# Second norm shared with ScalarE, and slot tables built token tile innermost, in the routing of a transformer block

### Which function is being tuned?

```python
x = x + ga * attention(h)
h = _layernorm(x, axis=-1) * (1 + cb) + sb          # the second norm
logits = h @ gate_w.T                               # [4096, 8]
m, sel = jax.lax.top_k(logits, 2)
...
for e in range(E):                                  # 8 experts
    out = out + wte[:, e:e + 1] * ((_silu(h @ w1[e].T) * (h @ w3[e].T)) @ w2[e].T)
x = x + gb * out
```

### What does the change do?

The second norm was two VectorE operations for each token tile; now ScalarE does the subtraction of the mean and the product with the inverse root for each tile, with `shift` (minus mean times inverse root) as its bias, two sequences ahead, and VectorE does one product and one sum over a whole sequence of four tiles. The order of VectorE's list around it changes, and the loads of `x` go out on ScalarE's queue at the phase's start. The slot tables are built in four groups of 16 token tiles: VectorE writes the one-hot of the slot tile and its product with the token tile's number (plus one) with the token tile innermost, and ScalarE lays both out in rows, one of them times the partition's number. GpSimd has no part in it any more, the third table is gone (a slot is unused where the number is 0), and the matmuls have 144 columns for 216.

```diff
+        shift = sb("shift", [128, NT])
         norm, hT = sb("norm", [128, 2, TB, D]), sb("hT", [128, 2, L])
...
         ident_row = sb("ident_row", [128, NS])
-        row_part = sb("row_part", [128, 3 * NS])
+        row_part = sb("row_part", [128, 2 * NS])
         cmp = sb("cmp", [128, NS * E])
...
         h_done, trans_done = sem("h_done"), sem("trans_done")
+        shift_done, norm_done, scaled = sem("shift_done"), sem("norm_done"), sem("scaled")
         h_out = sem("h_out")
...
-        hot = [a[:].bitcast(BF16)[:, 0:NT * 3 * NS].rearrange("p (t s n) -> p t s n", s=3, n=NS) for a in (pv, recip)]
+        GROUP = 16
+        HOT = 2 * NS * GROUP
+        pieces_of = lambda a, k: a[:].bitcast(BF16)[:, HOT * k:HOT * (k + 1)]
+        hot = [pieces_of(a, k).rearrange("p (t s n) -> p t s n", s=2, t=GROUP) for a, k in ((pv, 0), (pv, 1), (pv, 2), (recip, 0))]
+        by_tile_hot = [pieces_of(recip, k).rearrange("p (s n t) -> p s n t", s=2, t=GROUP) for k in (1, 2)]
...
-            def load_x(i):
-                sp.dma_start(x1[:, NT // 2 * i:NT // 2 * (i + 1), :], io["x"][:, NT // 2 * i:NT // 2 * (i + 1), :]).then_inc(x_in[i], 16)
-
             def load_pv(b):
...
                 if b == 0:
-                    load_x(0)
                     for par in range(2):
                         sp.wait_ge(keep["sums_out"][par], 16 * (NB * G // 2))
                     sp.dma_start(den[late, :], heads[late, DK, :]).then_inc(den_in, 16)
-                if b == 2:
-                    load_x(1)
             for b in range(EARLY, NB):
...
             act.dma_start(bias_out[:], io["bias_out"].partition_broadcast(128)).then_inc(w_in, 16)
+            for i in range(2):
+                tiles = slice(NT // 2 * i, NT // 2 * (i + 1))
+                act.dma_start(x1[:, tiles, :], io["x"][:, tiles, :]).then_inc(x_in[i], 16)
             for part in range(3):
...
+            def normalize(b):
+                act.wait_ge(shift_done, b // 4 + 1)
+                if b >= 2:
+                    act.wait_ge(scaled, b - 1)
+                for t in range(TB):
+                    at = TB * b + t
+                    last = nc.scalar.activation(norm[:, b % 2, t, :], x1[:, at, :], ACT.Identity,
+                                                bias=shift[:, at:at + 1], scale=root[:, at:at + 1])
+                last.then_inc(norm_done, 1)
+
             square_root(0)
+            normalize(0)
+            normalize(1)
             for b in range(NB):
                 if b == 2:
                     square_root(1)
+                if b + 2 < NB:
+                    normalize(b + 2)
                 copy_hT(b)
...
                 high_parts(piece)
-            for k in range(2):
-                act.wait_ge(hot_done, k + 1)
-                nc.scalar.activation(hot[k][:, :, 1, :], hot[k][:, :, 2, :], ACT.Copy, scale=partition).then_inc(by_part_done, 1)
+            for i in range(4):
+                act.wait_ge(hot_done, i + 1)
+                nc.scalar.activation(hot[i][:, :, 1, :], by_tile_hot[i % 2][:, 0, :, :].rearrange("p n t -> p t n"), ACT.Copy,
+                                     scale=partition).then_inc(by_part_done, 1)
+                act.wait_ge(by_place_done, i + 1)
+                nc.scalar.activation(hot[i][:, :, 0, :], by_tile_hot[i % 2][:, 1, :, :].rearrange("p n t -> p t n"),
+                                     ACT.Copy).then_inc(by_part_done, 1)
             for i in range(2):
...
                 add_bias(b)
-            for k in range(2):
-                pool.wait_ge(hot_done, k + 1)
-                nc.gpsimd.tensor_tensor(hot[k][:, :, 0, :], hot[k][:, :, 2, :],
-                                        number_bf[:, NT * k:NT * (k + 1), None].broadcast_to([128, NT, NS]),
-                                        ALU.mult).then_inc(by_place_done, 1)
-
         @block.tensor
...
             for i in range(4):
-                pe.wait_ge(by_part_done, i // 2 + 1)
-                pe.wait_ge(by_place_done, i // 2 + 1)
                 pe.wait_ge(lanes_done, i + 1)
-                for j in range(16):
-                    a = 16 * i + j
-                    last = nc.tensor.matmul(inv_ps[:, 0:3 * NS], lanes[i][:, :, j], hot[a // NT][:, a % NT, :, :].rearrange("p s n -> p (s n)"),
-                                            start=i == 0 and j == 0, stop=i == 3 and j == 15)
+                pe.wait_ge(by_part_done, 2 * i + 2)
+                for j in range(GROUP):
+                    last = nc.tensor.matmul(inv_ps[:, 0:2 * NS], lanes[i][:, :, j], hot[i][:, j, :, :].rearrange("p s n -> p (s n)"),
+                                            start=i == 0 and j == 0, stop=i == 3 and j == GROUP - 1)
             last.then_inc(inv_done, 1)
...
                 newton_rstd(nc, step, root[:, half_of], var[:, half_of], half[:, half_of])
+                nc.vector.scalar_tensor_tensor(shift[:, half_of], mean_var[:, half_of, 0], -1.0, root[:, half_of],
+                                               ALU.mult, ALU.mult).then_inc(shift_done, 1)
             def second_norm(b):
-                for t in range(TB):
-                    at = TB * b + t
-                    last = nc.vector.scalar_tensor_tensor(norm[:, b % 2, t, :], x1[:, at, :], mean_var[:, at, 0:1],
-                                                          parts[:, P_CB, b, :], ALU.subtract, ALU.mult)
-                step(last)
-                for t in range(TB):
-                    at = TB * b + t
-                    last = nc.vector.scalar_tensor_tensor(h[:, at, :], norm[:, b % 2, t, :], root[:, at:at + 1],
-                                                          parts[:, P_SB, b, :], ALU.mult, ALU.add)
-                last.then_inc(h_done, 1)
+                tiles = slice(TB * b, TB * (b + 1))
+                across = lambda part: parts[:, part, b:b + 1, :].broadcast_to([128, TB, D])
+                dve.wait_ge(norm_done, b + 1)
+                nc.vector.tensor_tensor(h[:, tiles, :], norm[:, b % 2, :, :], across(P_CB), ALU.mult).then_inc(scaled, 1)
+                dve.wait_ge(scaled, b + 1)
+                nc.vector.tensor_tensor(h[:, tiles, :], h[:, tiles, :], across(P_SB), ALU.add).then_inc(h_done, 1)
...
             dve.wait_ge(parts_done, 4)
+            residual(5)
             second_norm(0)
-            residual(5)
+            residual(6)
             second_norm(1)
-            residual(6)
-            second_norm(2)
             residual(7)
             variance(1)
+            second_norm(2)
+            inverse_root(1)
             second_norm(3)
-            inverse_root(1)
             for b in range(4, NB):
...
-            def tile_one_hot(k):
-                nc.vector.tensor_tensor(hot[k][:, :, 2, :], number_bf[:, None, 0:NS].broadcast_to([128, NT, NS]),
-                                        tile_bf[:, NT * k:NT * (k + 1), None].broadcast_to([128, NT, NS]),
-                                        ALU.is_equal).then_inc(hot_done, 1)
-
-            tile_one_hot(0)
+            def tile_one_hot(i):
+                if i >= 2:
+                    dve.wait_ge(by_part_done, 2 * i - 2)
+                nc.vector.tensor_tensor(by_tile_hot[i % 2][:, 0, :, :], number_wide[:, 0:NS, :],
+                                        tile_bf[:, None, 16 * i:16 * i + 16].broadcast_to([128, NS, 16]), ALU.is_equal).then_inc(hot_done, 1)
+
+            def times_place(i):
+                dve.wait_ge(hot_done, i + 1)
+                nc.vector.tensor_tensor(by_tile_hot[i % 2][:, 1, :, :], by_tile_hot[i % 2][:, 0, :, :],
+                                        number_bf[:, None, 16 * i + 1:16 * i + 17].broadcast_to([128, NS, 16]), ALU.mult).then_inc(by_place_done, 1)
+
+            dve.wait_ge(wide_done, 1)
             dve.wait_ge(h_out, 16 * NB)
-            tile_one_hot(1)
-            dve.wait_ge(wide_done, 1)
-            lane_one_hot(0)
-            lane_one_hot(1)
-            lane_one_hot(2)
-            lane_one_hot(3)
+            for i in range(4):
+                tile_one_hot(i)
+                lane_one_hot(i)
+                times_place(i)
             step(tt(diff[0][:], logits[:], wide(top[0]), ALU.subtract))
...
             dve.wait_ge(inv_done, 1)
-            step(nc.vector.tensor_copy(row_part[:], inv_ps[:, 0:3 * NS]))
-            place_no, part_no, used = (row_part[:, NS * i:NS * (i + 1)] for i in range(3))
+            place_no, part_no = (row_part[:, NS * i:NS * (i + 1)] for i in range(2))
+            step(nc.vector.tensor_copy(row_part[:], inv_ps[:, 0:2 * NS]))
             step(nc.vector.scalar_tensor_tensor(ident_row[:], place_no, 128.0, part_no, ALU.mult, ALU.add))
-            step(ts(place_no, ident_row[:], float(T), -float(T), ALU.is_ge, ALU.mult))
-            step(tt(keep["src"][:], ident_row[:], place_no, ALU.add))
-            step(ts(used, used, -1.0, 1.0, ALU.mult, ALU.add))
-            step(tt(used, used, spare_row[:], ALU.mult))
-            step(tt(keep["dst"][:], ident_row[:], used, ALU.add))
```

(5 more changed lines are left out.)

### Where does the old version spend its time?

The page is one execution under the profiler, slowest core; times in us unless marked ns, Lnnn a source line. Parts: engine busy times, 40 slices in busy tenths (PEclk is TensorE's granted clock), DMA queues, the critical chain, the costliest instruction groups (busy, mean ns, idle before and its releaser), DMA issues. The chain is left out here.

```text
span 731.9 us, 15709 instructions
## 1 busy us (share of the span) xinstructions
PE 585.9 (80%) x4073; PEld 412.0 (56%) x4105; DVE 521.0 (71%) x1552; ACT 427.4 (58%) x765; POOL 373.7 (51%) x580
## 2 busy tenths in 40 slices
PE   3777999999999999999764560569999999999900
PEld 2443554555555555555363460548888888888800
DVE  6967877777777777777128998936666666666587
ACT  2562878778888888787720342235555555555532
POOL 5120655555555555555537000546666666666425
PEclk9995999999999999999996555589999999999965
DMA  5100222222222222223298910011111111112175
GB/s 151 27 5 22 59 71 75 72 76 76 76 76 70 77 70 76 74 76 86 77 255 216 320 59 0 0 30 44 48 48 43 47 43 47 43 47 46 31 202 151
DMA packets 52935, 56.99 MB, mean 78 GB/s; under 512 B 8480, under 2 KB 34592, under 8 KB 52896
## 3 DMA queue, kind: packets, MB, share of 16 engines
q1 hardware_dynamic: 47216, 45.96, 22.3%
q0 software_dynamic: 4672, 9.45, 4.5%
q10 hardware_dynamic: 1008, 1.11, 0.5%
HBM read 25.04 MB, written 17.56 MB: 58 GB/s over the span
## 5 line engine op out<-in xcount | busy, mean ns | idle before, releaser
L449 DVE CUSTOM_DVE_ANT_0 b_unused<-b_max_ps,b_above 128x512 f32<-128x512 f32 (+2 forms) x384 | 185.5, 512 | 68.9 <-PE b_max_ps L483 50.0
L647 POOL TENSOR_SCALAR_AFFINE_SELECT b_probs<-b_probs 128x256 f32<-128x256 f32 (+1 forms) x320 | 109.6, 362 | 139.2 <-ACT b_probs L597 105.8
L597 ACT ACTIVATE b_probs<-b_ab_ps 128x1024 f32<-128x1024 f32 x128 | 131.2, 1028 | 25.3 <-PE b_ab_ps L511 23.3
L483 PE MATMUL b_max_ps<-k_bf,q_own 128*128 (+4 forms) x481 | 121.0, 310 | 23.5 <-DMA q_own<-q_bf 14.3
L483 PEld LDWEIGHTS b_max_ps<-k_bf,q_own 128*128 128x128 bf16 x512 | 42.6, 99 | 105.1 <-DVE b_row_max L449 71.5
L1231 POOL DMA_INDIRECT y_rows<-d_y,dst x72 | 70.9, 985 | 55.3 <-DVE d_y L1398 55.3
L511 PE MATMUL b_ab_ps<-q_pack,b_k_own 128*128 128x512 f32 (+2 forms) x384 | 96.0, 359 | 0.3 <-ACT b_probs L597 0.3
L541 PE MATMUL b_o_ps<-b_probs,v_aug 128*32 128x512 f32 (+3 forms) x1024 | 94.8, 444 | 1.2 <-POOL b_probs L647 1.1
L1384 DVE TENSOR_TENSOR d_g<-d_silu,d_ps 128x512 f32<-128x512 f32 x72 | 49.5, 688 | 54.7 <-ACT d_silu L1332 37.8
L1225 POOL DMA_INDIRECT d_h<-h_rows,src x72 | 69.7, 969 | 35.3 <-issue 21.2
L511 PEld LDWEIGHTS b_ab_ps<-q_pack,b_k_own 128*128 128x128 f32 x384 | 68.5, 192 | 12.9 <-issue 2.2
(11 more groups left out here) (201 smaller groups left out, 1124.4 us busy)
## 6 DMA issues: line engine op xcount, KB each, us to landing
sums<-out_T SPq DMA_DIRECT2D x32, 256.0 KB, 2.0
k_pack<-k_hi SPq DMA_DIRECT2D x64, 64.0 KB, 2.0
q_pack<-q_hi SPq DMA_DIRECT2D x64, 64.0 KB
w_lo<-in_w_T SPq DMA_DIRECT2D x4, 1024.0 KB, 9.1
d_y_both<-y_rows SPq DMA_DIRECT2D x8, 512.0 KB, 7.2
a_x<-in_x SPq DMA_DIRECT2D x4, 512.0 KB, 8.0
q_own<-q_bf SPq DMA_DIRECT2D x128, 8.0 KB
k_pack<-k_lo SPq DMA_DIRECT2D x32, 64.0 KB, 1.9
```

Source lines behind the costliest of these rows:

```text
L449: last = nc.vector.tensor_tensor_reduce(unused[:, at, c:c + n], max_ps[at][:, c:c + n], above[:, L - n:L], 1.0, -LOWEST, ALU.add, ALU.max, ...
L483: last = nc.tensor.matmul(bank[:, c:c + 128 * (i + 1)], q_own[:, gv, j, i * 128:(i + 1) * 128], k_bf[:, bass.ds(bv * L, 128 * (i + 1))], s ...
L597: nc.scalar.activation(probs[:, g % 2, j // 2, 1024 * (j % 2):1024 * (j % 2 + 1)], ab_ps[:, 1024 * (j % 2):1024 * (j % 2 + 1)], ACT.Exp, s ...
L647: nc.gpsimd.affine_select(out=p, in_=p, pattern=pattern, compare_op=ALU.is_ge, fill=0.0, base=0, channel_multiplier=-1).then_inc(masked, 1)
```

### What were the times without the change?

| what | us |
|---|---|
| device time, median of 3 (lowest to highest) | 733.42 (732.66 to 734.29) |
| the profiled execution's own time; its span | 733.67; 731.9 |
| last projection of the attention output ends, VectorE's last op of the second norm ends | 408.5, 433.8 |
| VectorE starts picking experts (L1059) | 439.30 |
| last logits copied by ScalarE | 438.40 |
| slot tables start, copy of the inverse out of PSUM starts | 453.56, 476.28 |
| `dst` written | 478.19 |
| first gather of the expert phase starts | 479.43 |
| GpSimd's two products in the slot tables (L883) | 6.28 from 456.19, 5.02 from 462.44 |
| one ScalarE ACTIVATE of 128x128 (L1326), of 128x512 (L817) | 0.28, 0.60 |
| VectorE busy within 374 to 453 us, within 453 to 471 us | 68.08, 17.93 |
| granted TensorE clock (share of full speed) within 453 to 471 us, 471 to 731 us | 0.50, 0.92 |

### What happened to the run time?

Run time went down by 0.71%.

The changed kernel takes 728.15 us, the median of four runs (727.64 to 729.64), against 733.72 us for the kernel before in the same runs: a ratio of 0.9929, 95% interval 0.991 to 0.9948. It is faster by 5.6 us; 721.5 us was forecast, with 727 as the upper end of the range.

What follows compares the result with a forecast made beforehand. The prediction took VectorE to bound both changed stages, with the expert phase only starting earlier. Savings of 6 us (norm) and 6.4 us (slot tables) made 12.4 us, so 721 us; it predicted 721.5 us, range 716.5 to 727.

Steps and rivals of the forecast that it cites:

- VectorE paces both stages before: Second norm and slot tables, kernel before: VectorE sets the pace, busy 68.08 of the 79 us before 453 and 17.93 of the next 18.
- VectorE's slot work falls to 16.2 us: Slot tables: without GpSimd and with cheaper one-hots, VectorE ends at 16.2 us instead of 22.7, about 6.4 us less.
- the odd first element: Slot tables: the product reads tile numbers from an odd element; losing the fast rate there would cost 2.4 us more.
- ScalarE's eight copies, about 1.14 us each, keep step: Slot tables: eight ScalarE copies at about 1.14 us keep step, so the 144-column matmuls end about 14 us after the start.
- The forecast of 6.4 us: Slot tables: saving expected from VectorE ending at 16.2 us instead of 22.7.
- The norm saves 8 us of VectorE, of which 2 are lost: Second norm: VectorE saves 8 us over eight sequences, waits keep some 2, so picking experts starts about 6 us earlier.
- The moved loads of x count as nothing: Loads of x in the routing phase: they move the same bytes, so no time gained or lost.
- The sum: Whole kernel: 6 us from the norm plus 6.4 from the slot tables, 12.4 us in all, giving 721 us.
- The rival, strided copies of over 4 us and about 738 us: Slot tables: ScalarE copies across 16-element strides take over 4 us, eight need 34 us, about 738 us; chance of slower 0.03.

### Why the prediction missed

The main cause is ScalarE in the slot tables. Each of its eight copies of 1152 16-bit elements reads across a stride of 16 elements and takes 2.27 us, or about 2.5 us with the product, where the same product read in order took 1.26 us. They run for 18.4 us in a row and set the length of the stretch, 21.50 us against 22.72 before. A second and smaller cause is the norm: it was to save 6 us and saved 3.3, because ScalarE had more to do there than was counted. With the strided reads shared between ScalarE and TensorE the stretch took 16.44 us and the kernel 724.3 us, where the changed kernel takes 728.15.

Point by point:

- **VectorE paces both stages before: right where the change acts.** In the kernel before VectorE does not wait between 402.3 and 439.3 us, and it is busy for 22.48 of the slot tables' 22.72 us. Ahead of 402.3 us it does wait, 5.8 us for the first residual alone.
- **VectorE's slot work falls to 16.2 us: right.** It was busy for 15.68 us. Its lane one-hots took 1.22 us each once GpSimd was out of the way, for 5.06 us beside it, the tile one-hots 0.76 and the products 0.83 us, so the odd first element did not cost the fast rate. The page "SBUF — State Buffer" of the Trainium skill, section "Who interferes with whom", says that a VectorE instruction with two inputs in the on-chip memory contends with a GpSimd instruction that reads it; the trace agrees, 5.06 us beside GpSimd and 1.22 us without.
- **"ScalarE's eight copies, about 1.14 us each, keep step": this is the step that failed.** The price was taken from a copy that read its elements in order (2.21 us for 2304), and the new copies read every sixteenth (the same product read in order took 1.26 us, so without the stride the price would have held). The prediction did see the stride, as the way to a slower kernel at over 4 us a copy, but left the likeliest case at no cost. ScalarE starts 0.8 us into the stretch, its eight copies run for 18.4 us, and the last matmuls and the start of the copy of their result take 2.3 us behind them, which is the 21.50 us measured. The forecast of 6.4 us became 1.2 us.
- **The norm saves 8 us of VectorE, of which 2 are lost: the mechanism was right, the sizes were not.** From the end of the first inverse root to the picking VectorE's busy time fell by 7.6 us (36.30 to 28.73). About 1 us of that is not the norm's: in the kernel before, its first operation ran into a sum of GpSimd and took 2.09 us instead of 1.13. Against a kernel with the old norm and without this collision the fall is 6.6 us. The four activations of 128x128 take 1.64 us a sequence and not 1 us: each takes 0.48 us (0.39 from start to start), where the row that it was sized by, a copy out of PSUM without a scale and bias per partition, took 0.28. No run separates how much the source and how much the two operands add. Over eight sequences that is 5 us more on an engine that was forecast to be just full. VectorE waits 2.7 us for it, 1.4 for the second square root and 1.3 for the norm, and another 0.8 for the last logits, which come late from TensorE's gate matmuls. What is left is 3.2 us in this stretch, and 3.3 from the phase's start by three traces with the old norm and five with the new; 6 were forecast.
- **The moved loads of x count as nothing: right.** With them put back alone the kernel took 728.62 us, against 728.15.
- **The sum.** The stages give 3.3 for the norm, 1.2 for the slot tables, 0.1 for the row operations and 0.7 to 0.9 in the expert phase, together about 5.4 us; 5.6 was measured, of 12.4 forecast. The gain in the expert phase was counted as nothing, and why it is there stays open.
- **The rival, strided copies of over 4 us and about 738 us: right in kind, wrong in size.** The reads cost little more than half of that. Copies that wrote their elements 144 apart instead took 5.3 us each, and that kernel took 749.83 us.

### What carries over to other kernels?

Price a copy by a row with the same access pattern on both sides, not by one with the same number of elements: here a stride of 16 elements doubled the time of a copy that read across it, and one of 144 more than quadrupled the time of a copy that wrote across it. When work moves from the limiting engine to another, add up the receiving engine's whole list for the stretch in the trace's own durations; both halves of this change filled ScalarE, and much of what VectorE gave up came back as its waits: 3.5 us of 6.6 in the norm, and 5.6 of 6.8 in the slot tables. And where two engines could each carry an awkward access, sharing it may bring both below the limit, when neither alone does: the stretch took 21.50 us with the strided reads on ScalarE, 20.01 with them on TensorE and 16.44 with them shared.

### What did the runs show of the hardware beyond that?

- 144 columns read 16 elements (32 bytes) apart by the matmuls took 4.43 us for 16 matmuls, 2.12 us in rows, both at a granted clock of 0.50, the 1.2 GHz level. The weights in these matmuls (the lane one-hots) are read 16 elements apart in either case, in the groups of 2.12 us too.
- The expert phase has the same code and yet was 0.5 to 1.1 us shorter in all six traces with the new slot tables (251.49 to 251.93 us) than in both of the kernel before (252.47, 252.63). Compared by its scatters, the difference is there at the first one (14.34 us after the first gather in both traces of before, 13.34 to 13.84 in the six others) and does not grow (218.30 us at the last in the kernel before, 217.60 after the change). The granted clock differs there. In the kernel before it had risen to 1.00, the 2.4 GHz level, during the last matmuls of the slot tables, fell back to 0.50 while TensorE idled, and came up again in the slice from 488 us, some 5 us after the first expert matmul at 483.65. After the change it had stayed at 0.50 throughout and came up in the slice from 480 us, some 3 us after the one at 478.14. But the earlier rise alone does not decide it: with the strided reads shared between ScalarE and TensorE the clock rose to 1.00 and fell back in the same way (1.00 from 466 to 468 us, 0.50 from 470), and yet it came up again some 3 us after the first expert matmul at 472.92, and the phase took 251.64 us. No run isolated what decides it.
- The same code ahead of the routing phase ended between 363.9 and 368.5 us in the traces, so single times of these kernels differ by more than the smaller parts of this change, and only the stretches cut at events tell those apart.
